# Copy of the x projection, step projection and softplus one slot earlier in a selective-scan decoder block

## The chip, the cores and the metric

One core of one Trainium2 chip runs the whole kernel. The metric is the device time of one execution in microseconds; lower is better. The engines are PE (matrix multiply; PEld is its weight load), DVE (vector), ACT (scalar and activation), POOL (GpSimd) and SP (issues DMAs).

## The reference, cut to what matters

`x` holds 8 images of 112 positions and 512 features. The block adds three sublayers to it: a selective scan, a cross attention over 375 context rows, and a quantised feed-forward layer. Only the first is touched here:

```
proj = layernorm(x) @ W_in + b_in            # 512 -> 2048
hidden, gate = split(proj)                   # 1024 each
conv  = silu(causal_depthwise_conv(hidden))  # 4 taps
dt_in, Bm, Cm = split(conv @ W_x)            # 128, 16, 16   (the x projection)
delta = softplus(dt_in @ W_dt + b_dt)        # 128 -> 1024   (the step projection and its softplus)
for each position t:  h = exp(delta_t * A) * h + (delta_t * conv_t) * Bm_t ;  y_t = sum_n h * Cm_t
x = x + ((y + conv * d_param) * silu(gate)) @ W_out + b_out
```

## The kernel before, in words

`decoder_block` does the scan sublayer image by image. The 1024 inner channels are 8 tiles of 128 (CT = 8), the 16 states are taken 4 at a time, and a **unit** is 2 channel tiles times 4 states, so an image has 16 units (UNITS) and four units make a group of 2 channel tiles. A unit k passes through a pipeline of engines:

- ACT `decays` (L1135): 8 exponentials (L1143) into one of four buffers of `dA` (RA = 4). A buffer is free when the scan four units before is done.
- DVE `inputs` (L1403): the product `u` (L1413), and once per group the product `dtx` (L1400).
- DVE `scan` (L1425): one scan instruction (L1430), which waits for `dA` and `u` of its unit.
- POOL `outputs` (L1022): a product with Cm (L1027) and, for 12 of the 16 units, a halving sum (L1031).
- PE `sum_states` (L1265): sums over states into a bank of PSUM (L1275), added to the skip term that ACT put there (`skip_term`, L1131).
- DVE `gated` (L1442): the product with the gate (L1449), once per group.

Beside the pipeline the next image is prepared: PE projects it (L1209, hidden half and gate half), mixes the conv taps (`mix_taps`, L1226), projects it with W_x (`project_x`, L1239) and with W_dt (`project_dt`, L1261); ACT copies between these (`keep_hidden` L1069, `keep_mixed` L1076, `silus` L1089 and L1095, `keep_xp` L1109 and L1111, `steps_of` with Softplus, L1120). PE also does the output projection of the image before (`project_out`, L1286, two halves), and DVE adds its residual (`residual`, L1457).

**What sets the order.** Each engine runs its own instruction list, written by a `period(b, ...)` function of 16 slots per image. `LAGS` says in which slot of its image a unit gets to a stage: unit k decays in slot k+2, gets its input in k+3, its scan in k+4, is summed in k+6, is gated in k+9. `SLOTS` says in which slot each step of the next image stands. Within a slot, ACT does the skip term, the decays, then the step of the next image; PE does its step first and then the sums; DVE does the input, the gate product, the residual, then the scan. There are nine periods: in period 0 no output projection stands yet, periods 1 to 6 hold everything, in period 7 no next image is prepared, period 8 is the tail.

Waits that matter here: `project_dt` waits until `keep_xp` has copied its input out of the bank `pre1`. `steps_of` waits for `project_dt`. `project_out` writes the bank `pre0`, which holds the first half of what Softplus reads, so its first half waits for the first half of Softplus:

```
if more and half == 0:
    pe.wait_ge(z_ready, 2 * b + 3)          # L1326, in front of project_out
...
def residual(b):
    dve.wait_ge(out_psum, 2 * b + 4)        # L1454, both halves of the output projection
```

On the SP queue, `spread` (L962) follows `keep_xp`: it stores `bcT` to memory (L968) and reads it back spread over all partitions (L971), for the next image's units. The residual's store (L989) and the next residual load (L992) stand behind it.

Behind the scan stage, `tail_blocks` does the attention and the feed-forward layer; the change touches neither.

Of the kernel before, what the change touches and what calls it, by code (L numbers as in the profile page):

```python
# [26 lines left out]

SLOTS = dict(

    hid=(0, 0), mix=(3, 4), gate=(6, 7), xp=9, dtp=11, out=(13, 14), last_out=(0, 7),  # L30

    z=12, res=15, last_res=11,

    kh=2, raw=5, silu=8, kx=10,

    halved=(0, 2, 3, 4, 6, 7, 8, 10, 11, 12, 14, 15),

# [1501 lines left out]
```

## Time and profile before

| what | us |
|---|---|
| median of 3 runs | 798.99 |
| lowest, highest run | 798.08, 801.08 |
| the profiled execution's own time | 799.71 |
| its span, first to last instruction | 797.8 |

The profile is of one execution, so sums of its rows are to be held against 799.71. The mean granted clock of PE was 0.935 of full speed. The scan stage of eight images takes from about 42 us to 506 us of the span; the rest is the start and the other two sublayers. In rows of a timeline, a bracket gives the time the engine sat idle before the instruction and what ended the wait.

### The profile page before, as it was taken

To read this page: it belongs to the slowest core of one execution; us is meant where nothing else is said; L and a number is where in the kernel's file an instruction comes from. 1 tells how busy PE (TensorE), PEld (TensorE's weight loads), DVE (VectorE), ACT (ScalarE), POOL (GpSimd) and SP (SyncE) were. 2 spreads that over 40 slices of the span, in tenths; PEclk is the share of its full clock that TensorE was granted. 3 is DMA by queue.
4 is the path that set the end of the run, shared out by engine and by line. 5 is a ranking of instruction groups with operands and counts; after the bars stand their busy time and mean duration, and the time that the engine had idled before them with its cause. 6 is when DMAs were issued, how large, how long until landed. Compare 5 with 4: busy or idle time off the path is not lost. (4 is left out here: it accounts for less than half of the span.)

```text
span 797.8 us, 11428 instructions
## 1 busy us (share of the span) xinstructions
PE 688.6 (86%) x4148; PEld 567.2 (71%) x4148; DVE 585.9 (73%) x649; ACT 529.3 (66%) x1518; POOL 394.7 (49%) x259
## 2 busy tenths in 40 slices
PE   4998699998998997998977686779999799994995
PEld 4898598797796995986964454567979489662442
DVE  5548899799899897998997999442561464427883
ACT  2739989989989999799899773325022211226872
POOL 1318698689798797887897896010110000000000
PEclk9999899999999999999998669898999799997998
DMA  8730200302002002003023400383367222402001
GB/s 246 284 130 1 93 2 2 115 2 90 27 1 94 24 1 94 24 2 116 1 94 126 170 0 23 101 229 102 107 218 198 91 103 78 104 5 72 28 27 40
DMA packets 36410, 65.13 MB, mean 82 GB/s; under 512 B 19233, under 2 KB 20257, under 8 KB 34818
## 3 DMA queue, kind: packets, MB, share of 16 engines
q1 hardware_dynamic: 33410, 51.82, 19.9%
q0 software_dynamic: 2944, 12.58, 4.9%
q8 instruction: 33, 0.54, 0.3%
q14 instruction: 23, 0.19, 0.1%
HBM read 48.78 MB, written 11.42 MB: 75 GB/s over the span
## 5 line engine op out<-in xcount | busy, mean ns | idle before, releaser
L1027 POOL TENSOR_TENSOR h<-h,bc 128x896 f32<-128x896 f32 x126 | 263.2, 2089 | 93.9 <-DVE h L1430 65.4
L1143 ACT ACTIVATE dA<-dt,a_neg 128x111 f32<-128x111 f32 x1024 | 293.3, 376 | 17.3 <-DVE h L1430 17.1
L1430 DVE TENSOR_TENSOR_SCAN h<-dA,u 128x896 f32<-128x896 f32 x128 | 257.2, 2010 | 14.3 <-ACT dA L1143 14.3
L1275 PE MATMUL yb<-h,ident 128*128 128x224 f32 x636 | 151.9, 385 | 32.7 <-POOL h L1031 22.6
L1275 PEld LDWEIGHTS yb<-h,ident 128*128 128x128 f32 x636 | 125.2, 207 | 52.2 <-POOL h L1031 19.2
L1413 DVE TENSOR_TENSOR u<-u,bc 128x896 f32<-128x896 f32 x128 | 140.6, 1099 | 6.4 <-issue 2.1
L1209 PE MATMUL pre<-hT,w_in 128*128 128x112 f32 x960 | 113.6, 279 | 1.6 <-DMA w_in<-in_L_attn_W_in_dram 1.3
L1209 PEld LDWEIGHTS pre<-hT,w_in 128*128 128x128 f32 x960 | 113.5, 196 | 2.1 <-DVE vec L1481 1.4
L1031 POOL TENSOR_TENSOR h<-h 128x448 f32<-128x448 f32 x95 | 108.4, 1141 | 7.5
L326 POOL DMA_DIRECT2D t_dram<-tern x16 | 10.1, 629 | 132.7 <-DVE tern L456 132.7
L1286 PE MATMUL pre<-w_out,ym 128*112 128x512 f32 x128 | 63.7, 644 | 10.8 <-ACT dt L1120 10.8
L1226 PE MATMUL pre<-hid,diag 128*128 128x112 f32 x512 | 59.3, 275 | 0.0
L1226 PEld LDWEIGHTS pre<-hid,diag 128*128 128x128 f32 x512 | 59.2, 192 | 0.0
L1286 PEld LDWEIGHTS pre<-w_out,ym 128*112 128x112 f32 x128 | 24.2, 194 | 41.0 <-issue 27.2
L366 ACT ACTIVATE prob<-kb,nmx 112x487 f32<-112x487 f32 x8 | 5.3, 662 | 55.8 <-DVE nmx L490 55.8
L735 PE MATMUL kb<-woT,oT 128*112 128x512 f32 x64 | 30.9, 639 | 0.0
L761 PE MATMUL kb<-w2T,hqT 128*128 128x512 bf16 x112 | 28.1, 408 | 3.1 <-ACT hqT L430 3.1
L1239 PE MATMUL pre<-conv,w_x 128*128 128x112 f32 (+1 forms) x224 | 27.2, 280 | 2.1 <-ACT gate L1095 2.0
L1261 PE MATMUL pre<-dtin,w_dt 128*128 128x112 f32 x128 | 20.1, 324 | 9.8 <-ACT bcT L1111 9.8
L1239 PEld LDWEIGHTS pre<-conv,w_x 128*128 128x128 f32 (+1 forms) x224 | 24.9, 159 | 5.2 <-issue 4.5
L641 PE MATMUL kb<-kvT,qT 128*112 128x375 f32 x64 | 24.2, 525 | 4.6 <-ACT kvT L360 3.8
L1261 PEld LDWEIGHTS pre<-dtin,w_dt 128*128 128x128 f32 x128 | 18.7, 232 | 12.2 <-issue 12.2
(168 smaller groups left out, 884.6 us busy)
## 6 DMA issues: line engine op xcount, KB each, us to landing
bc<-bc_dram SPq DMA_DIRECT2D x8, 1792.0 KB, 6.5
raw<-in_L_ffn_w_dram POOLq DMA_DIRECT2D x8, 1024.0 KB, 13.6
kv<-in_ctx_dram SPq DMA_DIRECT2D x6, 750.0 KB
w_in<-in_L_attn_W_in_dram SPq DMA_DIRECT2D x8, 512.0 KB, 6.9
t_dram<-tern POOLq DMA_DIRECT2D x16, 256.0 KB, 2.4
w_out<-in_L_attn_W_out_dram SPq DMA_DIRECT2D x1, 2048.0 KB, 14.1
x_dram<-x SPq DMA_DIRECT2D x8, 224.0 KB, 2.2
w_in<-x_dram SPq DMA_DIRECT2D x1, 1792.0 KB, 12.2
```

The costliest lines, as they stand in the source:

```text
L735: i = nc.tensor.matmul(bank[0:L, :], oT[:, k, q, :], woT[:, k, :], start=(k == 0), stop=(k == KD - 1))
L1027: i = nc.gpsimd.tensor_tensor(states, states, of_states(bc[p], 1, k), ALU.mult)
L1031: i = nc.gpsimd.tensor_tensor(states[:, :, 0:NU // 2, :], states[:, :, 0:NU // 2, :], states[:, :, NU // 2:NU, :], ALU.add)
L1143: i = nc.scalar.activation(dA[:, k % RA, (c * NU + n) * L + 1:(c * NU + n + 1) * L], dt[p][:, ct, 1:L], ACT.Exp, scale=a_neg[:, ct, state: ...
L1209: i = nc.tensor.matmul(dst[:, c * L:(c + 1) * L], w_in[:, k, (first + c) * P:(first + c + 1) * P], turned(b, k), start=(k == 0), stop=(k = ...
L1226: i = nc.tensor.matmul((pre1, pre0)[half][:, c * L:(c + 1) * L], diag[:, k, 4 * half + c, :], hid[:, 4 * half + c, k:k + L], start=(k == 0 ...
L1239: i = nc.tensor.matmul(pre1[0:m, lo:lo + L], w_x[:, c, first:first + m], conv[p][:, c, :], start=(c == 0), stop=(c == CT - 1))
L1261: i = nc.tensor.matmul((pre0, pre1)[half][:, c * L:(c + 1) * L], w_dt[:, ct * P:(ct + 1) * P], dtin[:, :], start=True, stop=True)
L1275: i = nc.tensor.matmul(yb[g % 2][:, 0:NC * L].rearrange("p (c t) -> p c t", c=NC), ident[:, :], h[:, k % RH, :, n, :], start=False, skip_g ...
L1286: i = nc.tensor.matmul(pre0[0:L, :], y[p][:, c, :], w_out[:, c, :], start=(c == 0), stop=(c == CT - 1))
L1413: nc.vector.tensor_tensor(u[:, k % RU, 0:NC * NU * L].rearrange("p (c n t) -> p c n t", c=NC, n=NU), dtx.unsqueeze(2).broadcast_to([P, NC, ...
L1430: nc.vector.tensor_tensor_scan(states, dA[:, k % RA, :], u[:, k % RU, 0:NC * NU * L], 0.0, ALU.mult, ALU.add).then_inc(scan_done, 1)
```

## The change

Four numbers of the slot table differ. `kx` (the slot in which ACT copies the x projection's result) goes from 10 to 9, `dtp` (PE's step projection) from 11 to 10, `z` (ACT's Softplus) from 12 to 11. `res`, `last_res`, `out` and `xp` keep their values. No instruction is added or removed.

```
-    hid=(0, 0), mix=(3, 4), gate=(6, 7), xp=9, dtp=11, out=(13, 14), last_out=(0, 7),
+    hid=(0, 0), mix=(3, 4), gate=(6, 7), xp=9, dtp=10, out=(13, 14), last_out=(0, 7),
-    z=12, res=15, last_res=11,
+    z=11, res=15, last_res=11,
-    kh=2, raw=5, silu=8, kx=10,
+    kh=2, raw=5, silu=8, kx=9,
```

## Rows read from the trace of the kernel before

**Rows 1.** The page's first part: busy time, share of the span, instructions.
```profile
PE 688.6 (86%) x4148; PEld 567.2 (71%) x4148; DVE 585.9 (73%) x649; ACT 529.3 (66%) x1518; POOL 394.7 (49%) x259
```
**Rows 2.** Busy per stretch: us, PE, PEld, DVE, ACT, POOL, clock, DMA share, GB/s.
```profile
207.45:261.83 54.38, 51.49 (x338) 45.77 (x337) 51.33 (x41) 51.57 (x170) 46.59 (x28) 0.97 0.12 43
```
**Rows 3.** Waits of DVE, 40 to 512 us: us in total, times, longest.
```profile
DVE x L1457 <- PE pre L1286: 24.8, 7, 5.0
```
**Rows 4.** Timeline of DVE: the residual of periods 1, 2, 4 and 6.
```profile
153.07 0.69 DVE L1457 TENSOR_TENSOR x<-pre,x 112x512 f32<-112x512 f32 x1 [4.95 <-PE pre L1286]
...
207.45 0.69 DVE L1457 TENSOR_TENSOR x<-pre,x 112x512 f32<-112x512 f32 x1 [2.48 <-PE pre L1286]
...
317.90 0.69 DVE L1457 TENSOR_TENSOR x<-pre,x 112x512 f32<-112x512 f32 x1 [4.18 <-PE pre L1286]
...
428.11 0.69 DVE L1457 TENSOR_TENSOR x<-pre,x 112x512 f32<-112x512 f32 x1 [3.94 <-PE pre L1286]
```
**Rows 5.** Timeline of period 3, slots 9 to 14: start, us, engine, instruction.
```profile
239.47 3.66 PE L1239 MATMUL pre<-conv,w_x 128*128 128x112 f32 x32
...
243.85 0.62 ACT L1131 ACTIVATE yb<-conv,vec 128x112 f32<-128x112 f32 x2
244.40 2.32 ACT L1143 ACTIVATE dA<-dt,a_neg 128x111 f32<-128x111 f32 x8
...
246.63 0.23 ACT L1109 COPY dtin<-pre 128x112 f32<-128x112 f32 x1
...
246.90 4.56 ACT L1143 ACTIVATE dA<-dt,a_neg 128x111 f32<-128x111 f32 x16
...
247.00 3.15 PE L1261 MATMUL pre<-dtin,w_dt 128*128 128x112 f32 x16 [1.46 <-ACT bcT L1111]
...
247.71 1.13 POOL L1031 TENSOR_TENSOR h<-h 128x448 f32<-128x448 f32 x1
...
249.95 3.00 PE L1275 MATMUL yb<-h,ident 128*128 128x224 f32 x12
...
251.48 1.28 ACT L1120 ACT_TABLE_LOAD   x1
...
252.77 2.06 ACT L1120 ACTIVATE dt<-pre,vec 128x112 f32<-128x112 f32 x8
...
253.91 3.69 PE L1286 MATMUL pre<-w_out,ym 128*112 128x512 f32 x8 [0.97 <-ACT dt L1120]
...
255.91 2.01 DVE L1430 TENSOR_TENSOR_SCAN h<-dA,u 128x896 f32<-128x896 f32 x1
256.15 2.33 ACT L1143 ACTIVATE dA<-dt,a_neg 128x111 f32<-128x111 f32 x8
```
**Rows 6.** Timeline of period 3, slots 2 to 5: hidden copies, taps, conv bias.
```profile
216.24 1.14 ACT L1069 COPY hid<-pre 128x448 f32<-128x448 f32 x2
...
218.94 3.72 PE L1226 MATMUL pre<-hid,diag 128*128 128x112 f32 x32
...
222.90 2.33 ACT L1143 ACTIVATE dA<-dt,a_neg 128x111 f32<-128x111 f32 x8 [1.00 <-DVE h L1430]
...
227.78 1.09 ACT L1076 ACTIVATE z<-pre,vec 128x112 f32<-128x112 f32 x4 [1.59 <-PE pre L1226]
```
**Rows 7.** Timeline: the output projection's first half in periods 4 and 5.
```profile
308.29 5.38 PE L1286 MATMUL pre<-w_out,ym 128*112 128x512 f32 x8 [2.61 <-ACT dt L1120]
...
364.37 3.69 PE L1286 MATMUL pre<-w_out,ym 128*112 128x512 f32 x8 [2.62 <-ACT dt L1120]
```
**Rows 8.** Timeline of period 0 (first two rows) and of period 1.
```profile
76.45 5.25 PE L1239 MATMUL pre<-conv,w_x 128*128 128x112 f32 x32 [2.01 <-ACT gate L1095]
...
80.83 0.62 ACT L1131 ACTIVATE yb<-conv,vec 128x112 f32<-128x112 f32 x2
...
144.69 2.01 DVE L1430 TENSOR_TENSOR_SCAN h<-dA,u 128x896 f32<-128x896 f32 x1
...
147.40 2.33 ACT L1143 ACTIVATE dA<-dt,a_neg 128x111 f32<-128x111 f32 x8
```

## The prediction

> **What bounds the kernel now.** I read the page's busy shares first, then the stretch of one full period, then DVE's waits, then the timeline around the wait that repeats. The shares over the span name PE [rows 1], but they mix stages. Within one full period of 54.38 us, PE, DVE and ACT are each busy for 51.3 to 51.6 us and POOL for 46.6 [rows 2], so no engine is full and three are nearly so: what sets the period is a ring of waits between them. DVE's list of waits shows where: nearly all of its lost time is in front of the residual, 24.8 us in seven waits on the output projection [rows 3]. The seventh belongs to the tail; the other six stand in periods 1 to 6. The wait is 2.5 us in periods 2, 3 and 5, and 4.95, 4.18 and 3.94 us in periods 1, 4 and 6 [rows 4]. Nothing else holds DVE in period 3 (51.33 busy, 2.48 waiting, the rest gaps of issue).
>
> Back from the residual in period 3: the output projection starts at 253.91, when Softplus has released its bank, after PE sat idle 0.97 us for it [rows 5]. Softplus stands on ACT behind the table load at 251.48, and that directly behind two units of decays (246.90 for 4.56). Its input was there earlier: the step projection ran from 247.00 to 250.15. So in slot 12 ACT's own order holds Softplus, and through it PE and DVE. The ring closes through PE: output projection, hidden projection, taps, then ACT's conv bias, which waits 1.59 us for the taps [rows 6].
>
> **The change, part by part**, in period 3's times.
>
> *Copy of the x projection (slot 10 to 9).* It would stand behind the decays that end at 243.85, where the skip term stands now, 2.78 us earlier than 246.63 [rows 5]. Its input, the x projection, ends at 239.47 + 3.66 = 243.13, so there is 0.7 us in hand. Cost nothing; if the matmuls before it run slowly, the cover is gone, and period 0 shows that case: there they took 5.25 us and end at 81.70, when ACT would have been free at 80.83 [rows 8]. I charge 0.87 us, once, and let it pass through whole. The two copies put 0.27 us (246.63 to 246.90) in front of the skip term and the decays of slot 10; the sum over states that waited for that skip term now stands behind the step projection, so nobody waits for it.
>
> *Step projection (slot 11 to 10).* Copy to matmul took 0.37 us, so it starts near 244.2 and ends between 246.4 and 247.4 (3.15 us here). The sums queued behind it (3 units; 12 of their 16 matmuls took 3.00 us) need POOL's result of 247.71 + 1.13 = 248.84 for the last one; they end between 249.7 and 251.0, before PE needs its next bank. PE's 1.46 us wait in front of it goes.
>
> *The DMAs.* On SP's queue the store and the spread read of `bcT` follow the copy, 2.8 us earlier. Nobody reads `bc` of the next image before the next period, and the residual's store behind them in the queue comes later than both: nothing.
>
> *Softplus (slot 12 to 11).* One unit of decays fewer stands ahead of it. A unit takes 2.24 us of ACT (244.40 to 246.63), so with the copies gone ahead the table load moves from 251.48 to about 249.13, 2.35 us earlier. The output projection follows the load by 253.91 - 251.48 = 2.43, so it starts at 251.56. From its start to the residual was 261.83 - 253.91 = 7.92 us (the next period's row bound in [rows 2] is that residual), so the residual could start at 259.48 instead of 261.83.
>
> *The added wait.* The decays of unit 10 now stand behind Softplus. They start 2.35 us before the present 256.15, so at 253.80, and end at 256.1. The scan of unit 10 is due at 255.91 [rows 5]. DVE therefore waits there, about 0.2 us in period 3 if nothing else moved. Behind that scan stand the input of unit 12 and the residual; POOL waits for it too.
>
> *What is late next.* DVE gains in a period what its new waits leave of the old one. ACT must keep up. Its present period of 54.38 holds waits of 1.00 (for a scan to free a buffer) and 1.59 [rows 6]. The first goes when DVE is earlier. The second shrinks only in part: between the first hidden copy and the conv bias ACT cannot be faster than PE's taps. In period 3 the taps start at 218.94 and the second bias at 227.78, 8.84 later; after the copy (216.24, first half done about 0.6 later, plus a little for the signal) that is 9.6 us at least, against 11.54 now. Ring: 54.38 - 11.54 + 9.6 = 52.45 us. PE's ring by way of Softplus is 54.38 - 2.35 = 52.03, and DVE alone needs 54.38 - 2.48 = 51.90. So ACT with the taps sets the new period, and DVE's wait settles at 52.45 - 51.90 = 0.55 us, at the scan of unit 10 or at the residual.
>
> *Sum.* Period 1: the scan of unit 10 stands at 144.69 while ACT's next decays start at 147.40, 2.71 later, where in period 3 it is 0.24; so the added wait is 0.2 + 2.5, near 2.65, against 4.95 now: 2.3 gained. Period 2, on the way to the steady state: about 0.75 against 2.48, 1.7. Periods 3 and 5: 0.55 against 2.48, 1.9 each. Periods 4 and 6: their old waits are longer because the output projection's first half ran slowly (5.38 us in period 4, 3.69 in period 5, both after 2.6 us of idle [rows 7]); if it stays slow there, 1.9 each; if not, 3.6 and 3.4. I take the first, as those rows show both outcomes after the same idle. Together 2.3 + 1.7 + 4 x 1.9 = 11.6, less 0.87 from period 0: 10.7 us. Period 7 and the other sublayers just move forward. 799.71 - 10.7 = 789.0 for the profiled execution, which is 0.7 above the median of the runs: 788.3.
>
> **The rivals.**
>
> *A. The output projection's first half runs at the lower clock in every period.* PE now has one idle gap per period instead of several, just in front of it (249.7 to 251.56 at the longest). A slow half takes 5.38 - 3.69 = 1.69 more, on PE's ring: 52.03 + 1.69 = 53.72. Then periods 2, 3 and 5 gain 0.66, 1 gains 0.6, 4 gains 2.35, 6 gains 2.1: 7.0 - 0.87, about 6.2, so 792.8. For it: period 4's row. Against: period 5's row, full speed after the same idle, and less idle in all. [...]
>
> *B. No change.* ACT keeps its two waits (1.00 and 1.59), because taps and scans stay as late for it as they are; its ring stays 54.38 and the freed time reappears at the scan of unit 10. About 799.9 with period 0. Against it: the taps hang on the output projection, which does start earlier.
>
> *C. Slower: the scan of unit 10.* Silu's block in slot 8 and Softplus's in slot 11 now have two decays fewer than four between them and the scan. Each us by which unit 10's decays end later than 256.1 costs DVE one us per period; beyond 1.9 us the change loses. With 2.8 us later the ring is 55.2, +0.85 in six periods and 0.9 from period 0: 805. What could do it is a dearer switch of ACT's function table. The rows have the load at 1.28 us, starting 0.02 after the decays end, with the first Softplus 1.29 after it [rows 5], and the switch back the same (254.83 to 256.15), so I see no such cost. The Trainium skill, "ScalarE: Activation LUTs", section "What ACT_TABLE_LOAD costs", adds about 1.38 us of draining to each switch, two switches here; by its figure the estimate would be this rival's 805, and this trace disagrees.
>
> **How the numbers follow.** Forecast 0.62, A 0.17, B 0.09, C 0.12 (with all else that makes unit 10 late). The forecast's own spread is 784 (periods 4 and 6 at full clock, 785.1, and about a us for the sublayers behind) to 791. The range reaches up past A to 796, leaving out B and C: 784 to 796. A measurement can tell some 0.5%, 4 us, from no change; forecast and A are both faster by more. Faster 0.79, same 0.09, slower 0.12.
>
> **What would show it.** Right: the residual's wait falls to some 0.5 us, Softplus's table load follows one unit of decays, periods near 52.5 us, a new wait of DVE on ACT at the scan of unit 10, longest in period 1, the conv bias's wait down from 1.59 to under 1. Wrong: first halves of the output projection at over 5 us in all periods (A); the period still at 54.4 with the wait moved (B); waits of over 2.5 us at the scan of unit 10 in periods 2 to 6 (C).

## The result, and the profile after

The changed kernel takes 789.56 us in the median of 4 runs (787.64 to 792.99), the kernel before 798.54 (795.75 to 801.08): a ratio of 0.989, 95% interval 0.9856 to 0.9924. The profiled execution of the changed kernel was its slowest, 792.99 us, with a span of 791.1.

DVE's waits between 40 and 512 us (us in total, times, longest) answer to [rows 3]:

```profile
DVE h L1430 <- ACT dA L1143: 19.4, 9, 8.0
DVE x L1457 <- PE pre L1286: 8.5, 4, 4.1
```

In the kernel before, the first of these lines reads

```profile
DVE h L1430 <- ACT dA L1143: 14.3, 4, 8.0
```

so three of its nine waits now, 14.3 us, stand in period 0, and the six in front of unit 10's scan make 5.1 us. The residual waits four times instead of seven, 8.5 us instead of 24.8, one of them (4.1) in the tail as before; in periods 1 to 6 it lost 20.5 us and now loses 4.4. In the timeline of DVE the new wait stands where the residual's was, in front of the scan of unit 10, with what is left of the residual's wait behind it; the rows of periods 1 to 6 answer to [rows 4]:

```profile
148.35 2.02 DVE L1430 TENSOR_TENSOR_SCAN h<-dA,u 128x896 f32<-128x896 f32 x1 [2.62 <-ACT dA L1143]
151.71 0.68 DVE L1457 TENSOR_TENSOR x<-pre,x 112x512 f32<-112x512 f32 x1
200.90 2.02 DVE L1430 TENSOR_TENSOR_SCAN h<-dA,u 128x896 f32<-128x896 f32 x1 [0.65 <-ACT dA L1143]
205.89 0.69 DVE L1457 TENSOR_TENSOR x<-pre,x 112x512 f32<-112x512 f32 x1 [1.55 <-PE pre L1286]
...
258.21 0.68 DVE L1457 TENSOR_TENSOR x<-pre,x 112x512 f32<-112x512 f32 x1
307.41 2.02 DVE L1430 TENSOR_TENSOR_SCAN h<-dA,u 128x896 f32<-128x896 f32 x1 [0.66 <-ACT dA L1143]
312.20 0.69 DVE L1457 TENSOR_TENSOR x<-pre,x 112x512 f32<-112x512 f32 x1 [1.34 <-PE pre L1286]
...
366.14 0.69 DVE L1457 TENSOR_TENSOR x<-pre,x 112x512 f32<-112x512 f32 x1 [1.55 <-PE pre L1286]
...
418.46 0.68 DVE L1457 TENSOR_TENSOR x<-pre,x 112x512 f32<-112x512 f32 x1
```

Period 3 in the timeline answers to [rows 5]: the copy directly behind one unit of decays, the step projection with almost no wait, Softplus's load behind two more units (two, since the copy itself stands a unit earlier), and PE idle for long in one place only, in front of the output projection:

```profile
242.35 0.24 ACT L1109 COPY dtin<-pre 128x112 f32<-128x112 f32 x1
...
242.74 2.01 PE L1261 MATMUL pre<-dtin,w_dt 128*128 128x112 f32 x16 [0.17 <-ACT bcT L1111]
...
247.35 1.02 PE L1275 MATMUL yb<-h,ident 128*128 128x224 f32 x4 [0.32 <-POOL h L1031]
247.79 1.28 ACT L1120 ACT_TABLE_LOAD   x1
...
250.23 3.69 PE L1286 MATMUL pre<-w_out,ym 128*112 128x512 f32 x8 [1.85 <-ACT dt L1120]
...
252.47 4.58 ACT L1143 ACTIVATE dA<-dt,a_neg 128x111 f32<-128x111 f32 x16
...
254.85 2.02 DVE L1430 TENSOR_TENSOR_SCAN h<-dA,u 128x896 f32<-128x896 f32 x1 [0.41 <-ACT dA L1143]
```

The stretches from residual to residual, periods 2 to 6, with the columns of [rows 2], show two kinds of period: 52.32 us at a mean granted clock of 1.00, and 54 us at 0.97.

```profile
151.71:205.89 54.18, 51.74 (x338) 44.58 (x337) 51.43 (x42) 53.17 (x176) 48.19 (x30) 0.97 0.12 44
205.89:258.21 52.32, 49.92 (x338) 44.28 (x337) 51.34 (x41) 50.04 (x165) 45.07 (x28) 1.00 0.13 45
258.21:312.20 53.99, 51.53 (x338) 44.64 (x337) 51.43 (x43) 52.98 (x175) 47.97 (x30) 0.97 0.12 44
312.20:366.14 53.94, 51.53 (x338) 44.72 (x337) 51.44 (x41) 51.86 (x171) 46.84 (x29) 0.97 0.12 44
366.14:418.46 52.32, 49.91 (x338) 44.27 (x337) 51.35 (x42) 50.04 (x165) 45.10 (x28) 1.00 0.13 45
```

In the three long ones the first half of the output projection took 5.2 to 5.4 us, as in period 2:

```profile
196.28 5.38 PE L1286 MATMUL pre<-w_out,ym 128*112 128x512 f32 x8 [2.08 <-ACT dt L1120]
```

From the residual of period 1 to that of period 6 the kernel before takes 428.11 - 153.07 = 275.04 us, the changed one 418.46 - 151.71 = 266.75, 8.29 less. Periods 0 and 1, counted from the scan of unit 1, take 2.39 less. What lies behind the last residual took 797.8 - 505.98 = 291.8 us before and 791.1 - 496.12 = 295.0 in this profile; the changed kernel's second profile (below) has 290.35 there, and the profiles of the experiments 290.4 to 294.8, so those 3 us belong to the execution and not to the change.

### The profile page after: what moved, and what is told of

Read it like the earlier page. It is cut to its first block and busy times, and to the rows that moved or that the text cites. A ratio compares the mean times of both kernels' runs of the same rounds, so it can differ in the third digit from the quotient of the medians.

```text
span 791.1 us, 11428 instructions
## 1 busy us (share of the span) xinstructions
PE 684.0 (86%) x4148; PEld 560.6 (71%) x4148; DVE 586.1 (74%) x649; ACT 529.7 (67%) x1518; POOL 394.9 (50%) x259
## 3 DMA queue, kind: packets, MB, share of 16 engines
q1 hardware_dynamic: 33410, 51.82, 20.5%
## 5 line engine op out<-in xcount | busy, mean ns | idle before, releaser
L1275 PE MATMUL yb<-h,ident 128*128 128x224 f32 x636 | 149.6, 380 | 33.1 <-POOL h L1031 23.8
L1275 PEld LDWEIGHTS yb<-h,ident 128*128 128x128 f32 x636 | 123.1, 203 | 52.7 <-POOL h L1031 23.1
L626 PE MATMUL kb<-hxT,hT 128*128 128x224 f32 x128 | 27.0, 372 | 1.1 <-ACT hxT L374 1.1
L1239 PE MATMUL pre<-conv,w_x 128*128 128x112 f32 (+1 forms) x224 | 25.6, 270 | 2.5 <-ACT gate L1095 2.1
L626 PEld LDWEIGHTS kb<-hxT,hT 128*128 128x128 f32 x128 | 25.3, 200 | 2.3 <-ACT hxT L374 2.0
## 6 DMA issues: line engine op xcount, KB each, us to landing
raw<-in_L_ffn_w_dram POOLq DMA_DIRECT2D x8, 1024.0 KB, 14.3
```

The costliest lines, as they stand in the source:

```text
L626: i = nc.tensor.matmul(banks[m // 2][:, 2 * L * (m % 2):2 * L * (m % 2 + 1)], w[:, k, m * P:(m + 1) * P], both(src, k), start=(k == 0), st ...
L1239: i = nc.tensor.matmul(pre1[0:m, lo:lo + L], w_x[:, c, first:first + m], conv[p][:, c, :], start=(c == 0), stop=(c == CT - 1))
L1275: i = nc.tensor.matmul(yb[g % 2][:, 0:NC * L].rearrange("p (c t) -> p c t", c=NC), ident[:, :], h[:, k % RH, :, n, :], start=False, skip_g ...
```

## The experiments

The theory: Softplus's place in ACT's order holds the output projection and through it the residual; after the change ACT's ring with the taps sets the period. Rival 1: the gain comes from the step projection, in front of which PE no longer sits idle. Rival 2: the residual's wait is slack. Rival 3: the slow first halves have nothing to do with PE's idle time in front of them. Rival 4: ACT sets the period before the change too. Rival 5: ACT's wait for the taps is slack.

The measure that tells most is the time from the residual of period 1 to that of period 6 in each profile, five periods (275.04 before, 266.75 in the first profile of the changed kernel). Each ratio is to the kernel before as it ran beside that kernel (medians of 799.34, 799.44 and 798.30 us):

| kernel | median us | ratio to before, 95% interval | five periods |
|---|---|---|---|
| changed, again | 788.91 | 0.9877 (0.9844 to 0.9909) | 266.41 |
| copy and step projection alone | 806.82 | 1.0104 (1.0071 to 1.0137) | 283.10 |
| Softplus alone | 786.98 | 0.9847 (0.9798 to 0.9896) | 262.40 |
| Softplus alone, again | 786.45 | 0.9856 (0.9823 to 0.9888) | 262.80 |
| Softplus one slot later than before | 818.57 | 1.0240 (1.0206 to 1.0274) | 290.16 |
| changed, with filling | 785.38 | 0.9841 (0.9800 to 0.9882) | 261.76 |
| changed, with filling, again | 785.61 | 0.9837 (0.9801 to 0.9874) | 261.72 |
| copy and step, with filling | 796.41 | 0.9986 (0.9963 to 1.0010) | 271.83 |
| before, with idle work on ACT | 801.25 | 1.0033 (1.0010 to 1.0056) | 275.00 |
| Softplus alone, with idle work on ACT | 794.89 | 0.9953 (0.9926 to 0.9981) | 267.23 |
| Softplus two slots up | 783.54 | 0.9823 (0.9786 to 0.9860) | 261.85 |
| filling, conv bias later | 785.56 | 0.9844 (0.9813 to 0.9875) | 260.58 |

**The copy and the step projection alone** (against the kernel before).

```
dtp=11 -> dtp=10      kx=10 -> kx=9      z=12
```

> Only the copy and the step projection move up; Softplus stays in slot 12. Theory (Softplus's place in ACT's order holds the output projection): no gain, time within 2 us of before, the residual's waits stay near 2.5 us or more, and PE's wait for Softplus grows by the 2.8 us that the step projection is earlier. Rival 1 (the gain comes from the step projection, which no longer leaves PE idle for 1.46 us): the change's gain of some 9 us is here, or most of it.

It is 8 us slower. Rival 1 falls, and so does the theory's "no gain and no loss": with the step projection done early, PE waits for Softplus in one piece of 4 us, and then runs the first half slowly in all six periods (5.1 to 6.8 us). Period 2 in its timeline:

```profile
191.93 2.01 PE L1261 MATMUL pre<-dtin,w_dt 128*128 128x112 f32 x16 [0.15 <-ACT bcT L1111]
...
201.62 6.23 PE L1286 MATMUL pre<-w_out,ym 128*112 128x512 f32 x8 [3.97 <-ACT dt L1120]
...
212.07 0.69 DVE L1457 TENSOR_TENSOR x<-pre,x 112x512 f32<-112x512 f32 x1 [5.04 <-PE pre L1286]
```

**Softplus alone.**

```
z=12 -> z=11      dtp=11      kx=10
```

> Only Softplus moves, from slot 12 to 11; copy and step projection stay in slots 10 and 11. Theory: the first half of the step projection ends near 248.2 in period 3's times, before ACT gets to Softplus at 249.1, so nearly the whole gain is here: 8 to 11 us faster than before. Rival 1: no gain.

The whole gain is here, 12.4 us by the medians where 8 to 11 were expected, and its five periods are 4.35 us shorter than the changed kernel's. Period 3 shows why: PE's longer wait stands in front of the step projection, as before the change; the slow stretch falls on that (3.23 us against 2.01), and the output projection follows the sums without a wait, at full speed. This is not free: the output projection starts later, and the residual waits 0.86 us for it. But behind a slow first half of the changed kernel it waits 1.3 to 1.6 us. Of the step projections of periods 1 to 6 two were slow here, and no first half was.

```profile
244.74 3.23 PE L1261 MATMUL pre<-dtin,w_dt 128*128 128x112 f32 x16 [1.46 <-ACT bcT L1111]
...
250.51 3.60 PE L1286 MATMUL pre<-w_out,ym 128*112 128x512 f32 x8
258.33 0.69 DVE L1457 TENSOR_TENSOR x<-pre,x 112x512 f32<-112x512 f32 x1 [0.86 <-PE pre L1286]
```

**Softplus one slot later** than in the kernel before.

```
z=12 -> z=13      dtp=11      kx=10
```

> Softplus one slot later than before (12 to 13), the rest as before. Theory: the output projection starts 2.24 us later in each of six periods, so 6 x 2.24 = 13 us slower, 811 to 815 by the clock, and the residual's wait near 4.7 us or more. Rival 1: no change. Rival 2 (the residual's wait is slack that some other wait replaces): under 5 us slower.

Slower, by 19 us where 13 were expected; rival 2 falls. The five steady periods take 58.03 us each, 3.65 more than the usual 54.38. In period 3, 2.24 of these are the decays, and 5.12 - 3.69 = 1.43 the slow first half:

```profile
261.16 5.12 PE L1286 MATMUL pre<-w_out,ym 128*112 128x512 f32 x8 [4.84 <-ACT dt L1120]
```

**The changed kernel again.**

> The changed kernel again, on this chip with the others. Theory: 8 to 11 us faster; DVE waits for unit 10's decays 2.6 us in period 1 and 0.4 to 0.7 in periods 2 to 6, whatever the clock; the first half of the output projection at about 5.3 us in some periods and 3.7 in the others, and a period is near 54 us in the first case and near 52.3 in the second. If the other sublayers' extra 3 us in the first profile is chance, it is gone or different here; if it belongs to the change, it is there again.

As expected: three slow first halves (5.38 us in periods 2, 4 and 6), three at 3.69. Here the x projection of period 0 ran slowly, and ACT waited for it, where in the first profile of the changed kernel it took 3.66 us and nobody waited:

```profile
77.55 5.27 PE L1239 MATMUL pre<-conv,w_x 128*128 128x112 f32 x32 [2.01 <-ACT gate L1095]
...
82.86 0.25 ACT L1109 COPY dtin<-pre 128x112 f32<-128x112 f32 x1 [0.83 <-PE pre L1239]
```

**Filling PE's idle time**, in the changed kernel (4 products) and in the one with copy and step projection alone (8). The products with zeros add nothing to the sums.

```
+  zeros = sb("zeros", [P, NC * L])        # cleared at the start
   if more and half == 0:
+      for _ in range(4):                  # 8 in the second kernel
+          nc.tensor.matmul(yb[1][:, 0:NC * L], ident[:, :], zeros[:, :], start=False, ...
       pe.wait_ge(z_ready, 2 * b + 3)
```

> The changed kernel with four products with zeros added on PE, into a bank of sums, in front of the wait for Softplus: they add nothing to the sums and fill most of the 1.85 to 2.1 us in which PE sat idle there. Theory (the slow first halves come from PE's idle time in front of them): the first half takes 3.7 us in all six periods, the residual's wait of 1.3 to 1.6 us in the slow periods goes, and the kernel is 3 to 5 us faster than the changed one (784 to 787). Rival 3 (the slow first halves have nothing to do with that idle time): still slow in about three of six periods, and the same time as the changed kernel, 788 to 790, or up to 1 us more.

> The kernel with copy and step projection alone moved up, which was 8 us slower than before, with eight such products with zeros in front of the output projection's wait, where PE sat idle for 4 us. Theory (its loss is the clock of the first half, 5.1 to 6.8 us against 3.7): the first half is back at 3.7 us in most periods and the time is back at that of before or under it, 792 to 799. Rival 3: no better, 805 to 808.

Both as the theory has it; rival 3 falls. In either kernel the first half takes 3.69 us in all six periods, and the periods are all alike: 52.35 us in the first, 54.37 in the second. A run of the first again gave the same:

> The changed kernel with the filling, again: 784 to 786, first halves at 3.7 us and periods of 52.35 us throughout.

Period 3 of the first filled kernel; the wait left on PE is 0.42 us (0.90 in period 1, about 0.4 in the others):

```profile
246.36 1.68 PE L1329 MATMUL yb<-zeros,ident 128*128 128x224 f32 x8
...
248.45 3.69 PE L1287 MATMUL pre<-w_out,ym 128*112 128x512 f32 x8 [0.42 <-ACT dt L1121]
...
253.05 2.02 DVE L1435 TENSOR_TENSOR_SCAN h<-dA,u 128x896 f32<-128x896 f32 x1 [0.47 <-ACT dA L1144]
256.40 0.68 DVE L1462 TENSOR_TENSOR x<-pre,x 112x512 f32<-112x512 f32 x1
```

**Idle work on ACT** behind Softplus, in the kernel before and in the one with Softplus alone moved.

```
   if s == at["z"]:
       steps_of(b + 1, 1 - p)
+      for i in range(4):                  # 112 elements each, into a tile that nobody reads
+          nc.scalar.activation(spare[:, i, :], a_neg[:, 0:7, :]..., ACT.Identity, bias=...)
```

> The kernel before with four idle activations of ACT (112 elements each, some 1.1 us together) behind Softplus in each of seven periods. Theory: there ACT has 2.6 us of waits in a period, and what follows Softplus is not on the ring that sets the period, so it costs little: under 3 us (799 to 802), mostly from periods 0 and 1, where DVE waits for decays anyway. Rival 4 (ACT sets the period before the change as after it): 7 us slower.

> The same four idle activations behind Softplus, in the kernel with Softplus alone moved up (787 us). Theory (there ACT's ring with the taps sets the period of 52.4 us, and unit 10's scan waits behind Softplus): each of seven periods grows by nearly the 1.1 us, 6 to 8 us slower than that kernel (793 to 795), and DVE's wait for unit 10's decays grows from 0.3 to 0.5 us to about 1.5. If PE's ring through the output projection set it: under 2 us slower.

The same 1.26 us of work cost the kernel before nothing in five periods (275.00 against 275.04, with two slow first halves in either) and the other one 267.23 - 262.40 = 4.83, or 1.0 per period. What it cost the kernel before, 1.2 us, came ahead of the residual of period 1. Rival 4 falls: ACT became the bound only with Softplus a slot up. Period 3 of the second, with the wait for unit 10's decays at 1.55 us:

```profile
252.62 1.26 ACT L1175 ACTIVATE spare<-a_neg,vec 128x112 f32<-128x112 f32 x4
...
257.56 2.02 DVE L1437 TENSOR_TENSOR_SCAN h<-dA,u 128x896 f32<-128x896 f32 x1 [1.55 <-ACT dA L1144]
```

**Softplus two slots up.**

```
z=12 -> z=10      dtp=11 -> dtp=10      kx=10 -> kx=9
```

> Copy and step projection as in the change, Softplus two slots up instead of one (12 to 10). Theory (the ring of ACT and the taps, 52.35 us in every period of the kernel with the filling, sets the period once the output projection is not late): the output projection no longer waits for Softplus, so PE's idle time and the slow first halves go, but the period stays at 52.4 and the wait for decays moves from unit 10 to unit 9: 784 to 787. If Softplus's place still set the period: another 2.2 us per period, some 775.

The periods are as expected, 52.37 us (the median, 783.54, is just under the 784 to 787 expected), though the output projection no longer waits for Softplus at all from period 2 on. The wait for decays stands at unit 9 now (the second scan ahead of the residual):

```profile
247.51 3.60 PE L1286 MATMUL pre<-w_out,ym 128*112 128x512 f32 x8
...
251.18 2.02 DVE L1430 TENSOR_TENSOR_SCAN h<-dA,u 128x896 f32<-128x896 f32 x1 [0.48 <-ACT dA L1143]
```

**The conv bias one slot later**, with the filling.

```
raw=5 -> raw=6
```

> The changed kernel with the filling, and ACT's conv bias one slot later (5 to 6), so that a unit of decays lies between the hidden copies and the bias and ACT need not wait 0.94 us for the taps. Theory (that wait is in ACT's ring): the wait goes, the period falls from 52.35 to DVE's own 51.9, 2 to 3 us faster than the filling alone (782 to 784), unless Silu or the gate projection behind the bias becomes late. Rival 5 (the 0.94 us are slack): no change.

The five periods fall by 1.2 us only (52.12 each against 52.35), and the median is that of the filling, where 2 to 3 us less were expected. ACT's wait for the taps is gone and every period is shorter for it, so that wait was not slack and rival 5 falls; but a new wait of 0.67 us came at the copy of the x projection, DVE still waits 0.22 us for unit 10's decays, and periods 0 and 1 lose more than the others gain (95.29 us from the scan of unit 1 to the residual of period 1, against 93.18 and 91.59 with the filling alone):

```profile
280.86 2.03 ACT L1077 ACTIVATE z<-pre,vec 128x112 f32<-128x112 f32 x8
295.88 0.25 ACT L1110 COPY dtin<-pre 128x112 f32<-128x112 f32 x1 [0.67 <-PE pre L1240]
```

Softplus alone was run again beside these:

> Softplus alone moved up, again, beside the filling on one chip: 786 to 788, and 1 to 3 us slower than the filling.

The intervals of Softplus alone, of Softplus two slots up and of the filling overlap; all three have five periods of 261.7 to 262.8 us, 3.6 to 5.0 us under the changed kernel's, so each is the better kernel by its trace, and which of them is best the runs don't tell.

## Why the prediction was right, and where it was wrong

The time came out 9.0 us under before, against 10.7 forecast (789.56 against 788.3), and the mechanism was the one named: with Softplus a slot up, the output projection starts earlier, and most of DVE's wait at the residual goes. How near the sum came is in part luck. Periods 2 to 6 gained 0.20, 2.06, 2.08, 0.44 and 3.51 us, where 1.7 and four times 1.9 were forecast: 8.29 in all against 9.3, but the terms missed wherever a slow first half came or went. Periods 0 and 1 gained 2.39 us in this profile and 1.20 in the second, against 2.3 - 0.87 = 1.43. Step by step:

- *Softplus a unit earlier*: from one residual to the next output projection were 253.91 - 207.45 = 46.46 us in period 3 and are 250.23 - 205.89 = 44.34, so 2.12 us less against 2.35 forecast.
- *The added wait at the scan of unit 10*: 2.62 us in period 1 against 2.65 forecast, 0.4 to 0.66 later against 0.55.
- *What is late next*: ACT's ring with the taps at 52.45 us. Measured 52.32 in undisturbed periods and 52.35 in periods 2 to 6 of the filled kernel; idle work on ACT then costs 1.0 of its 1.26 us per period, and before the change nothing. The sign "the conv bias's wait down from 1.59 to under 1" came in the filled kernel (0.94 in periods 2 to 6), in the changed one only where no slow first half lay just before (0.88 in period 2, 1.56 in period 3).
- *Period 0's 0.87 us*: 0.83 in one of two profiles of the changed kernel, none in the other.
- *The slow first halves*: I took two of six periods, as before. It was three, in both profiles, and rival A, which wanted six, was half right; its period of 53.72 was 53.9 to 54.2. That the cause is PE's idle time in front of them is shown by the filling: with the idle time cut from 1.85 us to 0.42 in period 3, and likewise in the others, no first half was slow. The Trainium skill ("TensorE: Matmul & The Clock Gate", "HAM oscillation — how this bites in real kernels") tells of a kernel in which long waits, some 3 to 5 us, made every group of matmuls behind them start at half clock; the pauses near 4 us of the copy and step projection alone agree, slow in all six periods. Here pauses near 2 us already did it in three of six periods.
- **The step that failed is the step projection**, with the copy ahead of it: "PE's 1.46 us wait in front of it goes", at no cost. That wait did not go, it moved. In the kernel before, PE's pauses lay partly in front of the step projection, where a slow stretch is hidden (3.15 us in period 3 and 2.01 in period 5, and either period 54.38 long), and partly in front of the output projection, where it is not. Moving the step projection up gathers them in front of the output projection. Alone that costs 8 us; inside the change it costs 4.35 us of the five periods, against Softplus alone, while the medians differ by 2 to 3 us and their intervals overlap. My term for these two edits was 0 (0.87 with period 0), and its error is hidden in the total because I carried over two slow halves from the kernel before; that is the luck.
- Rivals B and C did not come. Against C's cause, the load behind Softplus in the changed kernel starts at 251.18, 0.02 us after Softplus ends (249.08 + 2.08), so the draining that the Trainium skill ("ScalarE: Activation LUTs", "What ACT_TABLE_LOAD costs") adds to a switch does not show here.

## What to carry to other kernels

When an engine waits for a step that another engine's order holds back, moving that step alone is the test. Look whether its inputs are ready earlier, and leave the rest of the chain where it is unless it too is late. A wait on PE that costs nothing may still be worth its place, since what follows PE's pause may run at the lower clock: let it fall on the matmuls with the most slack (here a slow step projection made the residual wait 0.86 us, a slow first half 1.3 to 1.6). With three engines near full, work out the ring that comes next before hoping for more: here 2.5 us of wait per period were worth 2.0 in undisturbed periods, as ACT was 0.5 us behind.

## What the runs showed of the hardware

The granted clock fell often behind a pause of about 2 us but not always. In each profile of the changed kernel, behind pauses of 1.74 to 2.45 us, the first half took 3.69 us in three periods and 5.2 to 5.4 in the other three, with a slow and a full period by turns in the second one. The granted clock was 1.00 over the full half of period 3 (250.23 to 253.92) and 0.68 over the slow one of period 2 (196.28 to 201.66) in the first profile, so that a part of the slow one ran at 1.2 GHz and the rest at 2.4.

Behind pauses near 4 us (copy and step projection alone) the first half was slow in all six periods, up to 6.75 us at a granted clock of 0.54. With Softplus one slot later it was slow in five periods, behind 4.8 us, and full in period 1, behind 3.20. In periods 1 to 6 of no profile was a first half slow behind a pause of less than 1 us. How long PE sat idle just before does not settle it alone, then, and what else does stays open.
